# Second attention: products in the four ring banks, dense work between scores and products, router logits copied out at once

**Trace summary.** The page is one execution under the profiler, slowest core; times in us unless marked ns, Lnnn a source line. Parts: engine busy times, 40 slices in busy tenths (PEclk is TensorE's granted clock), DMA queues, the critical chain, the costliest instruction groups (busy, mean ns, idle before and its releaser), DMA issues.

```text
span 1964.0 us, 29707 instructions
## 1 busy us (share of the span) xinstructions
PE 1823.4 (93%) x11680; PEld 1493.5 (76%) x11680; DVE 1290.8 (66%) x1954; ACT 860.1 (44%) x1496; POOL 989.6 (50%) x708
## 2 busy tenths in 40 slices
PE   6689999999999999999999999999769888988877
PEld 5568888878888878888887888877657776777766
DVE  4897767677677676777667776776555665465542
ACT  4335434434444443444444444444445554554621
POOL 6446565665666655665565656653123323423330
PEclk9899999999999999999999999999779888988989
DMA  5123232332332323222323223223121121312311
GB/s 175 57 73 91 88 93 77 89 106 88 97 93 83 91 78 113 89 88 85 94 86 103 85 90 97 86 73 102 44 84 55 52 64 61 115 45 65 110 34 43
DMA packets 77321, 164.09 MB, mean 84 GB/s; under 512 B 8832, under 2 KB 9088, under 8 KB 76160
## 3 DMA queue, kind: packets, MB, share of 16 engines
q1 hardware_dynamic: 77184, 162.21, 26.7%
HBM read 153.78 MB, written 8.39 MB: 83 GB/s over the span
## 4 chain that ended last, share of the span: by engine, by line
PE 74%; DVE 14%; ACT 4%; issue 3%; POOL 3%; DMA 1%; POOLq 0%; SPq 0%; ACTq 0%; DVEq 0%
PE ring L414 21%; PE ring L415 20%; PE ring L416 20%; PE att L563 4%; PE att L483 2%; ACT sT L709 2%; PE att L414 2%; PE att L416 2%; PE att L415 1%; DVE sc L1122 1%; POOL w_lo L1362 1%; PE att L550 1%; DVE pT L1124 1%; DVE s_max L1113 1%; DVE sc L1114 1%
## 5 line engine op out<-in xcount | busy, mean ns | idle before, releaser
L1362 POOL TENSOR_TENSOR w_lo<-raw,w_hi 128x512 fp32r<-128x512 f32 (+1 forms) x472 | 698.0, 1492 | 579.3 <-ACT w_hi L709 579.0
L414 PE MATMUL ring<-act_hi,w_hi 128*128 128x512 f32 x1200 | 490.4, 409 | 36.4 <-POOL w_lo L1362 14.7
L415 PE MATMUL ring<-act_hi,w_lo 128*128 128x512 f32 x1200 | 479.6, 400 | 0.0
L416 PE MATMUL ring<-act_lo,w_hi 128*128 128x512 f32 x1200 | 478.3, 399 | 0.0
L709 ACT ACTIVATE w_hi<-raw 128x512 fp32r<-128x512 f32 (+1 forms) x472 | 310.6, 677 | 86.2 <-PE ring L416 42.6
L414 PEld LDWEIGHTS ring<-act_hi,w_hi 128*128 128x128 f32 x1200 | 233.5, 195 | 91.7 <-issue 17.4
L414 PE MATMUL ring<-o_hi,w_hi 128*128 128x512 f32 x704 | 280.1, 398 | 14.9 <-DVE o_lo L1079 9.1
L1362 POOL TENSOR_TENSOR q_lo<-roping,q_hi 128x512 fp32r<-128x512 f32 x128 | 166.2, 1298 | 243.1 <-ACT q_hi L709 243.1
L415 PE MATMUL ring<-o_hi,w_lo 128*128 128x512 f32 x704 | 276.6, 393 | 0.0
L416 PE MATMUL ring<-o_lo,w_hi 128*128 128x512 f32 x704 | 275.8, 392 | 0.0
L416 PEld LDWEIGHTS ring<-act_lo,w_hi 128*128 128x128 f32 x1200 | 232.2, 194 | 51.3
(11 more groups left out here) (120 smaller groups left out, 2652.4 us busy)
## 6 DMA issues: line engine op xcount, KB each, us to landing
raw<-in_stream SPq DMA_DIRECT2D x232, 320.0 KB, 2.9
raw<-in_stream SPq DMA_DIRECT2D x240, 256.0 KB, 2.6
raw<-in_xT SPq DMA_DIRECT2D x16, 256.0 KB, 2.6
y_T<-y_acc SPq DMA_DIRECT2D x4, 1024.0 KB, 4.9
raw<-y_T SPq DMA_DIRECT2D x16, 256.0 KB, 2.9
x<-in_xT SPq DMA_DIRECT2D x16, 256.0 KB, 4.1
out_T<-x SPq DMA_DIRECT2D x4, 1024.0 KB, 4.4
roping<-in_idx SPq DMA_DIRECT2D x1, 768.0 KB, 6.8
```

The costliest lines, as they stand in the source:

```text
L414: nc.tensor.matmul(out, w[0], x[0], start=start, stop=False)
L415: nc.tensor.matmul(out, w[1], x[0], start=False, stop=False)
L416: return nc.tensor.matmul(out, w[0], x[1], start=False, stop=stop)
L1362: return nc.gpsimd.tensor_tensor(out, whole, f(hi), ALU.subtract)
```

**Starting point.**

- time, median of 3 runs: 1967.95 us (1964.6 to 1970.37)
- the profiled execution: time, span: 1965.95 us, 1964.0 us
- busy in the span: TensorE products: 1823.4 us (93%)
- VectorE, GpSimd, ScalarE: 1290.8, 989.6, 860.1 us
- mean granted TensorE clock: 0.952 of full
- first scores of the second attention: 1358.6 us
- first product of unit 0; last of unit 15: 1379.0; 1874.9 us

**Computes.**

```python
def _L0_attn_ref(x, w_q, w_k, w_v, w_o):          # 32 heads of 16
    def proj(w):
        y = jnp.einsum('bsd,ed->bse', x, w)
        return y.reshape(B, S, HEADS, D_K).transpose(0, 2, 1, 3)
    q, k, v = (proj(w_q), proj(w_k), proj(w_v))
    scores = jnp.einsum('bhqd,bhkd->bhqk', q, k) / jnp.sqrt(jnp.float32(D_K))
    attn = jax.nn.softmax(scores, axis=-1)
    out = jnp.einsum('bhqk,bhkd->bhqd', attn, v)
    return jnp.einsum('bse,oe->bso', out.transpose(0, 2, 1, 3).reshape(B, S, HIDDEN), w_o)
...
x = x + _L0_attn_ref(_L0_cond_ref(x, ...), ...)    # first attention: 32 heads of 128, low-rank adapters
x = x + _L0_ffn_ref(_L0_cond2_ref(x, ...), ...)    # logits -> top 2 of 8 experts -> gates, twice
```

**Change tried.**

- The products of a unit go to the four ring banks (`pv0` to `pv3`, one use of each) and no longer to `att`. All four must be free before the products start; they come free when the attention output has been split.
- The scores keep their form and `att`; half 0 of a unit follows the products of the unit before at once. The values' projection moves to the end of the unit before, behind the queries and keys, so that three projections stand between scores and products.
- VectorE works the maximum and difference of both halves before the sums; the low parts of both halves' probabilities stand last.
- The router's logits are read out of their bank in a step of their own (`routed_logits`), ahead of the routing.
- The transposed scores and the probabilities of the second attention have buffers of their own; the zeroing of its value tiles goes from VectorE to GpSimd.

```diff
@@ TensorE @@
             def scores2(u, q):
                 for which in ("sq", "sk"):
                     taken((which, u))
-                if q:
-                    pe.wait_ge(s_evac, soft2(u, 0) * 4 + 4)
-                elif u:
-                    pe.wait_ge(o2_ok, u * 4)
+                if u or q:
+                    pe.wait_ge(s2_evac, u * 8 + q * 4)
...
             def values2(u):
+                out = [opened((f"pv{b}", u)) for b in range(BANKS)]
                 pe.wait_ge(p_ok, soft2(u, 1) + 1)
-                pe.wait_ge(s_evac, soft2(u, 1) * 4 + 4)
                 taken(("svT", u))
...
-                                ins = nc.tensor.matmul(att[:, b, tile(t)], v[q][quarter(b), t, :],
-                                                       p[q][quarter(b), heads, :],
+                                ins = nc.tensor.matmul(out[b][:, tile(t)], v[q][quarter(b), t, :],
+                                                       p[quarter(b), q, t * GROUP:(t + 1) * GROUP, :],
...
             def unit(u):
-                values2(u - 1) if u else values(STEPS - 1)
-                proj2("sv", u)
+                if u:
+                    values2(u - 1)
+                scores2(u, 0)
                 if u == 0:
                     for which in ("ho", "y0", "y1", "y2", "y3"):
                         wo(which, STEPS - 1)
+                taken(("sv", u))
+                turn(("svT", u), lambda t: v_f[:, tile(t)])
                 if c and hb == 0:
                     out2(0, c - 1)
-                if c and hb == 1:
-                    logits(0, c - 1)
+                if c and hb in (1, 3):
+                    logits(hb // 2, c - 1)
                 if c and hb == 2:
                     turn_gates(0, c - 1)
-                if c and hb == 3:
-                    logits(1, c - 1)
-                scores2(u, 0)
+                scores2(u, 1)
                 if u == 0:
                     lora_o(CHUNKS - 1)
                 if c and hb == 0:
                     out2(1, c - 1)
...
-                scores2(u, 1)
...
-                taken(("sv", u))
-                turn(("svT", u), lambda t: v_f[:, tile(t)])
+                if c and hb in (1, 3):
+                    down(hb // 2, c - 1)
+                    turn_logits(hb // 2, c - 1)
                 if u < UNITS - 1:
-                    proj2("sq", u + 1)
-                    proj2("sk", u + 1)
+                    for which in ("sq", "sk", "sv"):
+                        proj2(which, u + 1)
...
                 if c and hb == 2:
-                    for j in (1, 2, 3):
+                    for j in range(KC):
                         base(0, j, c - 1)
                         up(0, j, c - 1)
@@ ScalarE @@
             def unit(u):
-                if u == 0:
-                    attention_out(STEPS - 1)
-                else:
+                if u:
                     attention_out2(u - 1)
-                values_f("sv", u)
-                refill("sv", u)
+                scores_out2(u, 0)
...
+                turned_values(u)
                 if c and hb in (1, 3):
                     logits_out(hb // 2, c - 1)
+                exponent(soft2(u, 0), half(sc2, 0), HD2 ** -0.5)
...
+                scores_out2(u, 1)
...
+                exponent(soft2(u, 1), half(sc2, 1), HD2 ** -0.5)
@@ VectorE @@
+            def routed_logits(layer, c):
...
+                    free(name, nc.vector.tensor_copy(rt["l"][:, :, :], src))
...
             def unit(u, chain):
+                if u:
+                    attention_lo2(u - 1)
+                softmax_first2(u, 0)
...
-                softmax_first(soft2(u, 0), 0)
+                softmax_first2(u, 1)
...
-                softmax_second(soft2(u, 0), 0)
-                softmax_first(soft2(u, 1), 1)
-                values_lo2(u)
-                probs_lo(soft2(u, 0), 0)
-                softmax_second(soft2(u, 1), 1)
+                values_lo2(u)
+                softmax_second2(u, 0)
...
+                if c and hb in (1, 3):
+                    routed_logits(hb // 2, c - 1)
+                softmax_second2(u, 1)
                 if u < UNITS - 1:
                     queries_lo(u + 1)
                     keys_lo(u + 1)
-                probs_lo(soft2(u, 1), 1)
+                probs_lo2(u, 0)
+                probs_lo2(u, 1)
```

More of the change, by code:

```diff
@@ L63, in ring_order @@
             o += [(f"b{j}", c - 1) for j in range(KC)]
-    o += [("sq", 0), ("sk", 0)]
+    o += [("sq", 0), ("sk", 0), ("sv", 0)]
     for u in range(UNITS):
         c, hb = divmod(u, KC)
-        o += [("sv", u)]
         if u == 0:
-            o += [(n, STEPS - 1) for n in ("ho", "y0", "y1", "y2", "y3")]
+            o += [(n, STEPS - 1) for n in ("ho", "y0", "y1", "y2", "y3")] + [("svT", u)]
             o += [(f"b{j}", CHUNKS - 1) for j in range(KC)]
+        else:
+            o += [(f"pv{b}", u - 1) for b in range(BANKS)] + [("svT", u)]
         if c:
@@ L85, in ring_order @@
         if c and hb == 2:
-            o += [("m1", c - 1), ("m2", c - 1), ("m3", c - 1)]
+            o += [(f"m{j}", c - 1) for j in range(KC)]
+    o += [(f"pv{b}", UNITS - 1) for b in range(BANKS)]
     c = CHUNKS - 1
@@ L112 @@
 ORDER = ring_order()
-USE, PIECE_OF, PIECES, FINAL = {}, {}, [], []
-for _n, _name in enumerate(ORDER):
-    USE[_name] = _n % BANKS, _n // BANKS
+USE, FREED, LAST, PIECE_OF, PIECES, FINAL = {}, {}, {}, {}, [], []
+_bank, _uses, _frees, _last = 0, [0] * BANKS, [0] * BANKS, [None] * BANKS
+for _name in ORDER:
+    _bank = 0 if _name[0] == "pv0" else _bank
+    _frees[_bank] += _name[0][:2] != "pv"
+    USE[_name], FREED[_name], LAST[_name] = (_bank, _uses[_bank]), _frees[_bank], _last[_bank]
+    _uses[_bank] += 1
+    _last[_bank] = _name
+    _bank = (_bank + 1) % BANKS
     _what = content(*_name)
@@ L251, in build @@
             own = sb("own", [P, CHUNKS, CT], U8, first)
+            k_hi, k_lo = (sb(n, [P, CT], F32R, first) for n in ("k_hi", "k_lo"))
+            p_hi, p_lo = (sb(n, [P, TILES * GROUP, T], F32R, first) for n in ("p_hi", "p_lo"))
+            sT, sc, pT = (sb(n, [P, TILES * GROUP, T], of=first) for n in ("sT", "sc", "pT"))
+            mask_u = sb("mask_u", [P, CHUNKS * TILES, T], U8, first)
+            mask_f = sb("mask_f", [P, CHUNKS * TILES, T], of=first)
         with ExitStack() as second:
+            k2_hi, k2_lo = (sb(n, [P, CT], F32R, second) for n in ("k2_hi", "k2_lo"))
             v2_hi, v2_lo = ([sb(f"{n}{q}", [P, TILES, P], F32R, second) for q in range(2)] for n in ("v2_hi", "v2_lo"))
             q2_hi, q2_lo = (sb(n, [P, 2, CT], F32R, second) for n in ("q2_hi", "q2_lo"))
[L255 to L258, removed]
+            sT2 = sb("sT2", [P, TILES * GROUP, T], of=second)
+            sc2, pT2 = (sb(n, [P, 2, TILES * GROUP, T], of=second) for n in ("sc2", "pT2"))
+            p2_hi, p2_lo = (sb(n, [P, 2, TILES * GROUP, T], F32R, second) for n in ("p2_hi", "p2_lo"))
             act_hi.append(sb("act_hi2", [P, KC, CT], F32R, second))
@@ L268, in build @@
         a_f, hm = h_f[:, 0, :], h_f[:, 1, :]
-        ring = [ctx.enter_context(nc.psum_tensor(f"ring{b}", [P, CT], F32)) for b in range(BANKS)]
+        banks = ctx.enter_context(nc.psum_tensor("ring", [P, BANKS, CT], F32))
+        ring = [banks[:, b, :] for b in range(BANKS)]
         att = ctx.enter_context(nc.psum_tensor("att", [P, TILES, CT], F32))
@@ L315, in by_pair, with half @@
         def by_pair(r):
-            return att[quarter(r), :, :].rearrange("p b (a g t) -> p b a g t", a=TILES, g=GROUP)[:, :, :, r, :]
+            return banks[quarter(r), :, :].rearrange("p b (a g t) -> p b a g t", a=TILES, g=GROUP)[:, :, :, r, :]
+        def half(x, q):
+            return x[:, q, :, :]
         def of_parity(v, q):
@@ L424, in opened @@
                 assert next(order) == name, name
-                b, n = USE[name]
-                if n:
-                    pe.wait_ge(ring_free[b], n)
+                if LAST[name] is not None:
+                    taken(LAST[name])
                 if name in PIECE_OF:
                     pe.wait_ge(lo_ok, ready(PIECE_OF[name]))
-                return ring[b]
+                return ring[USE[name][0]]
             def full(name, ins):
@@ L435, in taken @@
             def taken(name):
-                b, n = USE[name]
-                pe.wait_ge(ring_free[b], n + 1)
+                if name[0][:2] == "pv":
+                    pe.wait_ge(o2_ok, name[1] * 4 + 4)
+                else:
+                    pe.wait_ge(ring_free[USE[name][0]], FREED[name])
             def block_of(out, name, x, stop=True):
@@ L547, in scores2 @@
                 for t in range(TILES):
-                    for i, (k, x) in enumerate(((k_hi, q2_hi), (k_lo, q2_hi), (k_hi, q2_lo))):
+                    for i, (k, x) in enumerate(((k2_hi, q2_hi), (k2_lo, q2_hi), (k2_hi, q2_lo))):
                         for r in range(GROUP):
@@ L674, in _ @@
             proj2("sk", 0)
+            values(STEPS - 1)
+            proj2("sv", 0)
```

(141 more changed lines are left out.)

85 lines of the change are left out of this document (25 added, 60 removed).

**Outcome.** New time over old: 1.0197, so slower.

The changed kernel takes 2006.24 us (2001.88 to 2008.08), the kernel before, on the same chip, 1966.43 us: a ratio of 1.0197, with a 95% interval of 1.0171 to 1.0222. It is about 40 us slower. (This median of before is over four runs, the 1967.95 us above over three.) The profiled execution took 2007.8 us with a span of 2006.0 us.

A forecast was written before the change was run, and what follows sets the result against it. From about 1340 us on, each unit's softmax was taken to hold TensorE, through idling and a lower clock. Terms 11 + 14 + 14 + 12 - 14 gave 37 us gained: 1931 us, range 1895 to 1962.

The forecast's parts named there:

- wait for the router's logits: Dense work on TensorE waiting for a bank that holds router logits, 11.0 us: forecast to go wholly, 11 us gained.
- wait of the scores: Scores of half 1 waiting for ScalarE to read half 0, 22.3 us: other work partly fills it, 14 us gained.
- wait of the products for the softmax: Products waiting for the probabilities' last low part, 42.3 us: dense work behind scores hides 14 in chunks 1 to 3.
- waits for the four banks, ahead of the products and behind: Products need all four banks and hold them until the output is split: about 1 us lost per unit, 14 in all.
- busy time, by the clock: TensorE's granted clock from about 1340 us on: fewer pauses give clock back, an estimated 12 us over twelve units.
- the sum of the links of one unit's softmax: Chunk 0, products to products: the new order's links give about the same as 27.2 us, so nothing gained there.
- The forecast's way to the slow side: Four-bank hold stops the ring around products, 4 us in each of 16 units; about 1981 us; slower had chance 0.10.

**Why the prediction was wrong.**

The forecast was 1931 us, 37 us faster; measured are 2006.24 us, 40 us slower. The main cause is the place of two pieces of work in the in-order queues of ScalarE and VectorE. ScalarE splits the probabilities of the second half only after the copy of the next unit's values, which waits for a dense block of TensorE, and after the weights that follow it; before, that copy stood in the next unit. VectorE takes the maximum of the second half before the sums of the first, and idles until the second half's scores have been read. With these two exchanged and all else left as changed the kernel took 1958.45 us: 47.8 us less, which is the whole loss and 8 us more. Of the 49.4 us between the two profiled spans, 31.3 are busy time of the same TensorE products and 18.1 idle time.

The forecast was a sum of terms, and the traces give each of them (us gained; "products" are those of probabilities and values; the waits are TensorE's from 1340 us on, the busy time is of the whole span):

| term | forecast | changed kernel | the two queues reordered as well |
|---|---|---|---|
| wait for the router's logits | 11 | 11.0 | 11.0 |
| wait of the scores | 14 | 21.3 | 20.8 |
| wait of the products for the softmax | 14 | 1.5 | 27.6 |
| waits for the four banks, ahead of the products and behind | -14 | -40.2 | -48.0 |
| dense blocks waiting for the reader of the turned values | 0 | -10.6 | -10.6 |
| busy time, by the clock | 12 | -24.7 | 6.6 |
| sum | 37 | -41.7 | 7.4 |
| span of the profiled execution | | -42.0 | 7.4 |

The waits that the table leaves out differ by about 2 us.

Three terms failed. The first is the sum of the links of one unit's softmax, which was to show that dense work behind the scores hides 14 of the 42 us that products waited. It said that the values' projection leaves the chain. On TensorE it did, but ScalarE's copy of that projection stood ahead of the last split, so the chain still ran through it: in one unit the turned probabilities were ready at 1435.04 us and their split started at 1444.09. The products' wait for the softmax measured 40.8 us, against 42.3 before; with the split put first alone the kernel took 1986.13 us, with the sums put first alone 1991.91. The same sum said that a unit of chunk 0 would last as long as before. Three of them did, nearly (90.6 us against 87.7), but not for the reason given: with the two queues reordered they took 72.3. The Trainium skill's Perfetto Trace Analysis, section "Tensor Engine Instruction (MATMUL, LD_WEIGHTS)", notes that ScalarE and VectorE are strictly first in, first out; the trace agrees, with a ready split held 9 us behind a copy that waited for TensorE and splits that waited for DMA.

The term for the hold of the four banks was mis-sized. The forecast gave it 14 us. In the changed kernel the products waited 20.2 us for the last readers of the banks, and the turning of the next values 20.0 us for the split of the output. With the queues reordered the two together were 48.0 us. For a further 10.6 us dense blocks waited for a bank with the turned values, which are turned earlier than before while their reader still stands behind the second half's maximum in VectorE's queue; the forecast has no term for that. Putting the products into the ring in the old order, nothing else, cost 87 us. The forecast's way to the slow side was this hold, 64 us and 1981 us in all. The hold is real, but taking it out of the changed kernel did not help: with the products back in the scores' banks alone the kernel took 2030.19 us, and with it left in place and the two queues reordered the kernel is 0.4% faster than before. Half of the loss in time from products to products, 20.0 of 40.5 us, lies in the three units of head block 2 in the later chunks, where TensorE had been idle for 0.5 of 92.3 us. They took 112.3 us changed and 112.1 with the queues reordered, so there the reordering gained nothing, and its gain came in the other units. Of the 19.7 us that stayed there, 11.6 are idle time, 7.7 of it waits for the split of the output, and 8.1 are busy time at a lower clock (granted 0.82 and 0.91 in two of the three units, where it was 1.00). No run took the hold out of the reordered kernel, so its worth there rests on the trace alone. The Trainium skill's TensorEngine Tiling, "Gotcha 1: PSUM Pressure", says that different row tiles write to different PSUM banks; the kernels here all write the four 32-row products of a unit to four banks, and no run shows another form.

The forecast expected 12 us back from the clock, by fewer pauses. The opposite came: the same 11680 products were busy 24.7 us longer, and the mean granted clock fell from 0.952 to 0.935. With the queues reordered, and the pauses ahead of the products shorter, it was 0.952 again. The term hung on fewer and shorter pauses, and the products' wait for the softmax fell only then, to 14.7 us.

Two terms held. The logits' wait of 11.0 us went wholly, as forecast. The scores' wait for the read of the first half went from 22.3 to 1.0 us, more than the 14 us forecast.

**What to carry to other kernels.**

Before summing a chain by its links, write down for each link what stands ahead of it in its engine's queue, and what that in turn waits for: a link that stands behind the last dense block in its queue cannot be hidden by the dense work. A stall in a queue is not gone when it leaves one link's way: the activations that waited for DMA held the scores in one order, the probabilities in the next and the output in the third. Putting a result into a shared ring of banks made it wait for the last reader of each of those banks and made later users wait for its own readers; price both sides with the traces' durations, unit by unit. Where two such places lie on one chain, undoing one can show only part of its price (14.3 and 20.1 us here, 47.8 together).

**What the runs showed of the hardware.**

The same products of a unit took 5.39 us at the lower clock level (granted 0.50, 1.2 GHz) and 2.90 us at the upper one (1.00, 2.4 GHz). In the changed kernel they took 5.39 us after a pause of 10.47 us, and the scores right behind them 2.80 us, where those scores took 1.56 in the kernel before, with dense work in front of them; with the queues reordered the same unit's products followed a pause of 1.21 us and took 2.91. So a long pause before small products was paid for twice, once as idle time and once in the work behind it. The pause just before them is not the whole of it: in two units of the kernel before, products took 5.33 and 5.23 us after a pause of 0.7 us.
